# Vision tower prologue on one core: order of the first transfers, and which engine scales, splits and evicts the first blocks

## The edit

Blocks 1 and 2 are loaded straight after the first, without waiting for it, and the key and value weights for the folding are requested by ScalarE before its first split. ScalarE, no longer VectorE, scales the values, and applies the last step of the key folding (one activation with a scale and a bias for each half). ScalarE evicts the first block's results before it splits the third block. VectorE folds the local keys between the splits of blocks 0 and 1, splits block 2 of group 0 and block 0 of group 1, which GpSimd did before; GpSimd starts with block 2 of group 1.

```diff
--- before.py
+++ after.py
@@ -109,6 +109,7 @@
         rows = {n: sb("row_" + n, [P, C]) for n in KEPT_ROWS}
         gv_bias = sb("gv_bias", [P, 2])
         small = sb("small", [P, 16])
+        key_shift = sb("key_shift", [P, 2, 2])
         newton = sb("newton", [P, 2, 32])
         var = sb("var", [P, 32])
         gwv_fold = sb("gwv_fold", [P, 2, C])
@@ -252,6 +253,7 @@
         group_kept = sem("group_kept")
         patch_out = sem("patch_out")
         pre, pre_v = sem("pre"), sem("pre_v")
+        values_scaled, keys_shifted = sem("values_scaled"), sem("keys_shifted")
         cls_exp, cls_moved, cls_gathered = sem("cls_exp"), sem("cls_moved"), sem("cls_gathered")
         ffn_in, pad_zero = sem("ffn_in"), sem("pad_zero")
         h_in = [sem(f"h_in_{i}") for i in range(2)]
@@ -296,9 +298,9 @@
         DT = 10
 
         W_SPLIT = 5
-        WV_SCALED, GWV_SCALED = 2, 4
+        KEYS_FOLDED = (3, 8)
         PRE_SETUP = 9
-        SQ_DONE = GWV_SCALED + 5 + 2 + 5 + 4 + 3
+        SQ_DONE = 3 + 2 + 3 + 4 + 3
         QHAT_DONE = SQ_DONE + 1 + 1 + NR + 3
         GQ_DONE = QHAT_DONE + HEADS
         SETUP_V = GQ_DONE + 2
@@ -368,11 +370,8 @@
             def row(n, done):
                 sp.dma_start(rows[n][:, :], a[n].rearrange("(o c) -> o c", o=1).broadcast_to([P, C])).then_inc(done, 16)
 
-            load(0, 0)
-
-            sp.wait_ge(raw_in[0], RAW)
-            load(0, 1)
-            load(0, 2)
+            for j in range(NB):
+                load(0, j)
             weight(gwkv, "ga_wkv", class_in)
             row("ga_ln_kv_g", class_in)
             weight(router, "w_router", class_in)
@@ -458,12 +457,11 @@
             n += 2 + E
             assert n == MASKS
 
-            def split_lo(g, j, begun=None):
+            def split_lo(g, j):
 
                 c, n = BLKS[j]
 
-                if begun is None:
-                    begun = 2 * (NB * g + j - NB)
+                begun = 2 * (NB * g + j - NB - 2)
                 pool.wait_ge(lo_made, NB * g + j)
                 pool.wait_ge(hi_made, 2 * NB * g + 2 * j + 1)
                 pool.tensor_tensor(x_lo[:, 0:KFULL, c:c + n], x_raw[:, 0:KFULL, c:c + n],
@@ -477,8 +475,7 @@
                                   x_hi[END_LO:P, KFULL + 1, c:c + n].bitcast(F32), ALU.subtract).then_inc(lo_made, 1)
 
 
-            split_lo(0, 2, begun=0)
-            split_lo(1, 0, begun=2)
+            pool.wait_ge(lo_made, NB + 2)
             split_lo(1, 2)
 
 
@@ -657,18 +654,37 @@
                 if nxt:
                     front_keys(g + 1)
 
-            split_hi(0, 0)
             act.dma_start(col_vectors[:, :, :], a["cols"]).then_inc(fold_in, 16)
             act.dma_start(wkv[:, :, :], mpn(a["la_wkv"])).then_inc(fold_in, 16)
             act.dma_start(rows["la_ln_kv_g"][:, :],
                           a["la_ln_kv_g"].rearrange("(o c) -> o c", o=1).broadcast_to([P, C])).then_inc(fold_in, 16)
+            def scale_values(w, f, gn):
+                for m in range(2):
+                    act.activation(f[:, m, :], w[:, m, C:2 * C], ACT.Copy, scale=cols[gn][:, m:m + 1])\
+                        .then_inc(values_scaled, 1)
+
+            def shift_keys(b, f):
+                act.wait_ge(pre_v, KEYS_FOLDED[b])
+                for hc in range(2):
+                    act.activation(f[:, hc, :], f[:, hc, :], ACT.Identity, scale=SCALE, bias=key_shift[:, b, hc:hc + 1])\
+                        .then_inc(keys_shifted, 1)
+
+            split_hi(0, 0)
+            act.wait_ge(fold_in, 48)
+            scale_values(wkv, wv_fold, "la_ln_kv_g")
             split_hi(0, 1)
+            conv_move(0, 0, 0)
+            conv_move(0, 0, 1)
+            shift_keys(0, wk_fold)
             split_hi(0, 2)
-            for n in range(4):
-                conv_move(0, 0, n)
+            act.wait_ge(class_in, 48)
+            scale_values(gwkv, gwv_fold, "ga_ln_kv_g")
+            conv_move(0, 0, 2)
+            conv_move(0, 0, 3)
             split_hi(1, 0)
             conv_move(0, 0, 4)
             conv_move(0, 0, 5)
+            shift_keys(1, gwk_fold)
             split_hi(1, 1)
             split_hi(1, 2)
             conv_move(1, 1, 0)
@@ -823,6 +839,8 @@
 
             def query_keys(g):
 
+                if isinstance(g, int) and g == 0:
+                    pe.wait_ge(keys_shifted, 2)
                 pe.wait_ge(act_front, g * AF + 3)
                 pe.wait_ge(conv_moved, g * 2 * NB + 2 * NB)
                 for pair in ((0, 1), (2, 3)):
@@ -1030,6 +1048,7 @@
                 last.then_inc(pre, 1)
 
             def class_query_keys():
+                pe.wait_ge(keys_shifted, 4)
                 pe.wait_ge(pre_v, GQ_DONE)
                 for m in range(2):
                     for hc in range(2):
@@ -1098,10 +1117,10 @@
             for m in range(2):
                 last = pe.matmul(ps[:, 4, E:2 * E], mean_ones[:, :], router[:, m, :], start=(m == 0), stop=(m == 1))
             last.then_inc(pre, 1)
-            pe.wait_ge(pre_v, WV_SCALED)
+            pe.wait_ge(values_scaled, 2)
             value_means(0, wv_fold)
             conv_part(0, 2 * NPR + 6, 6)
-            pe.wait_ge(pre_v, GWV_SCALED)
+            pe.wait_ge(values_scaled, 4)
             value_means(1, gwv_fold)
             conv_part(0, 2 * NPR + 12, 3 * NPR - 18)
             pe.wait_ge(pre_v, SQ_DONE)
@@ -1326,8 +1345,6 @@
                               w_hi[:, KCH, :].bitcast(F32), ALU.add).then_inc(w_split, 1)
             def split_lo(g, j):
                 c, n = BLKS[j]
-                if g >= 1:
-                    dve.wait_ge(lo_made, NB * g + j)
                 dve.wait_ge(hi_made, 2 * NB * g + 2 * j + 1)
                 dve.tensor_tensor(x_lo[:, 0:KFULL, c:c + n], x_raw[:, 0:KFULL, c:c + n],
                                   x_hi[:, 0:KFULL, c:c + n].bitcast(F32), ALU.subtract)
@@ -1337,42 +1354,34 @@
                 dve.tensor_tensor(x_hi[END_LO:P, KFULL + 1, c:c + n], x_raw[END_LO:P, KFULL + 1, c:c + n],
                                   x_hi[END_LO:P, KFULL + 1, c:c + n].bitcast(F32), ALU.subtract).then_inc(lo_made, 1)
 
-            def scale_values(w, f, gn):
-                for m in range(2):
-                    first(dve.tensor_scalar(f[:, m, :], w[:, m, C:2 * C], cols[gn][:, m:m + 1], None, ALU.mult))
-
             def fold_keys(b, f, gn):
                 first(dve.tensor_tensor(f[:, :, :], ps[:, 6 + b, :].rearrange("p (h c) -> p h c", h=2),
                                         rows[gn][:, :].unsqueeze(1).broadcast_to([P, 2, C]), ALU.mult))
                 dve.wait_ge(pre_v, made)
                 first(dve.tensor_reduce(small[:, 0:2], f[:, :, :], AX_X, ALU.add))
                 dve.wait_ge(pre_v, made)
-                first(dve.tensor_scalar(small[:, 2:4], small[:, 0:2], -1.0 / C, None, ALU.mult))
-                dve.wait_ge(pre_v, made)
-                for hc in range(2):
-                    first(dve.tensor_scalar(f[:, hc, :], f[:, hc, :], small[:, 2 + hc:3 + hc], SCALE,
-                                            ALU.add, ALU.mult))
+                first(dve.tensor_scalar(key_shift[:, b, :], small[:, 0:2], -SCALE / C, None, ALU.mult))
 
             def center_values(b, f):
+                dve.wait_ge(values_scaled, 2 * b + 2)
                 first(dve.tensor_tensor(f[:, :, :], f[:, :, :],
                                         ps[:, 2 + b, 0:C].unsqueeze(1).broadcast_to([P, 2, C]), ALU.subtract))
 
             split_lo(0, 0)
             dve.wait_ge(masks_made, MASKS)
             dve.wait_ge(fold_in, 48)
-            scale_values(wkv, wv_fold, "la_ln_kv_g")
-            assert made == WV_SCALED
-            split_lo(0, 1)
-            dve.wait_ge(class_in, 48)
-            scale_values(gwkv, gwv_fold, "ga_ln_kv_g")
-            assert made == GWV_SCALED
             dve.wait_ge(pre, 1)
             fold_keys(0, wk_fold, "la_ln_kv_g")
+            assert made == KEYS_FOLDED[0]
+            split_lo(0, 1)
+            split_lo(0, 2)
+            dve.wait_ge(class_in, 48)
             dve.wait_ge(pre, 5)
             center_values(0, wv_fold)
             first(dve.tensor_copy(v_bias[:, :], ps[:, 4, 0:2]))
             dve.wait_ge(pre_v, made)
             fold_keys(1, gwk_fold, "ga_ln_kv_g")
+            assert made == KEYS_FOLDED[1]
             first(dve.tensor_copy(gv_bias[:, :], ps[:, 4, 2:4]))
             first(dve.tensor_copy(earlier_r[:, :], earlier[:, :]))
             first(dve.tensor_copy(same_seq_r[:, :], same_seq[:, :]))
@@ -1661,6 +1670,7 @@
                     front(g + 1, beside_front)
 
             class_norm()
+            split_lo(1, 0)
             for i in range(4, 2 * NB):
                 window_sums(0, 0, i)
             front(0, lambda: split_lo(1, 1))
```

## What the kernel has to compute

```python
# tokenizer: patch convolution as a matrix product, then local attention over 3x3 windows
pe = conv(pixel_values, conv_w, stride=14)                   # C = 256 channels, 12 x 12 patches an image
red = mean over each 3x3 window of pe                        # 16 windows an image
q = layernorm(red, la_ln_q) @ la_wq
k, v = layernorm(win, la_ln_kv_g, la_ln_kv_b) @ la_wkv       # 9 keys a window, 8 heads
local_out = red + softmax(q * C**-0.5 @ k) @ v @ proj + b
# one class token an image attends to the 16 windows with ga_wq, ga_wkv in the same way
cls_out = cls + softmax(gq * C**-0.5 @ gk) @ gv @ ga_proj + b
h = concat(cls_tok, local_out @ mod_w + mod_b, cls_out)      # 18 rows an image, 128 images
h = h + attention(layernorm(h))
h = h + moe_ffn(layernorm(h), w_router, w_fc, w_gate, w_proj)   # 16 experts, top 2
```

## Baseline

| what | value |
|---|---|
| time, median of 3 | 753.12 us (749.68 to 753.13) |
| the profiled execution | 750.3 us, span 748.8 us |
| TensorE busy | 672.0 us (90%) |
| VectorE busy | 499.8 us (67%) |
| ScalarE busy | 379.5 us (51%) |
| GpSimd busy | 293.6 us (39%) |
| first block of pixels landed, first convolution matmul | 11.3 us, 13.0 us |
| TensorE's longest waits before 70 us | 13.0 us (first data), 7.5 us (an eviction by ScalarE), 5.1 us (window sums by VectorE) |
| DMA engines' busy share, 0:5, 5:10, 10:15, 15:20 us | 0.58, 0.76, 0.51, 0.98 |

### Profiler output for the unedited kernel

How to read it: one execution, slowest core, us unless ns; L and a number is a source line. 1 busy time by engine, 2 the same in 40 slices (tenths; PEclk the granted TensorE clock), 3 DMA queues, 4 the chain that set the end, 5 groups by cost and what they waited for, 6 DMA issues and landing times.

```text
span 748.8 us, 15845 instructions
## 1 busy us (share of the span) xinstructions
PE 672.0 (90%) x5229; PEld 622.0 (83%) x5229; DVE 499.8 (67%) x1611; ACT 379.5 (51%) x785; POOL 293.6 (39%) x204
## 2 busy tenths in 40 slices
PE   3578899999999999999999999999998677079998
PEld 2578799999999999999999999999987555068877
DVE  3585667768686776868677686867776478861156
ACT  1244455655556565555656555555442554573343
POOL 2232535645535564553556455355300501340000
PEclk9799999999999999999999999999999988689999
DMA  6964071624426163442716344260022007400012
GB/s 197 261 197 125 2 195 26 183 76 121 132 64 189 26 177 79 117 132 65 190 28 174 82 114 132 64 193 13 1 69 60 19 17 196 142 1 1 0 45 83
DMA packets 56649, 74.67 MB, mean 100 GB/s; under 512 B 5203, under 2 KB 54055, under 8 KB 56615
## 3 DMA queue, kind: packets, MB, share of 16 engines
q1 hardware_dynamic: 55239, 72.80, 35.1%
q10 hardware_dynamic: 1376, 1.42, 0.7%
HBM read 69.34 MB, written 4.85 MB: 99 GB/s over the span
## 4 chain that ended last, share of the span: by engine, by line
PE 80%; DVE 10%; DMA 3%; ACT 3%; issue 2%; SPq 1%; POOL 1%; DVEq 0%
PE ps L794 29%; PE ps L951 9%; PE ps L981 9%; PE ps L943 5%; PE ps L1229 4%; PE ps L833 3%; DMA x_raw<-in_x 2%; PE ps L857 2%; PE ps L1272 2%; PE ps L820 2%; PE ps L846 2%; PE ps L1241 2%; PE ps L868 2%; PE ps L1147 1%; PE ps L1253 1%
## 5 line engine op out<-in xcount | busy, mean ns | idle before, releaser
L469 POOL TENSOR_TENSOR x_lo<-x_raw,x_hi 128x1512 fp32r<-128x1512 f32 (+1 forms) x45 | 157.0, 3488 | 258.1 <-DVE patch L1491 107.3
L794 PE MATMUL ps<-x_hi,w_hi 128*128 128x378 f32 (+1 forms) x564 | 177.5, 359 | 10.8 <-ACT pe_t L552 10.2
L794 PE MATMUL ps<-x_lo,w_hi 128*128 128x378 f32 (+1 forms) x376 | 129.2, 344 | 0.0
L794 PE MATMUL ps<-x_hi,w_lo 128*128 128x378 f32 (+1 forms) x376 | 128.7, 342 | 0.0
L794 PEld LDWEIGHTS ps<-x_hi,w_hi 128*128 128x128 f32 x564 | 104.1, 192 | 12.9 <-issue 8.9
L1587 DVE BATCH_NORM_STATS2 stats<-tok 126x6 f32<-126x256 f32 x160 | 63.1, 420 | 52.8 <-ACT tok L608 52.8
L951 PE MATMUL ps<-qk,pe_t 128*126 128x112 f32 x640 | 83.3, 273 | 0.0
L981 PE MATMUL ps<-spread,tok 126*128 126x112 f32 (+1 forms) x640 | 79.4, 279 | 2.8 <-DVE spread L1645 2.8
L981 PEld LDWEIGHTS ps<-spread,tok 126*128 126x128 f32 x640 | 75.4, 195 | 5.7 <-DVE spread L1645 5.6
L951 PEld LDWEIGHTS ps<-qk,pe_t 128*126 128x126 f32 x640 | 77.5, 191 | 0.0
L552 ACT ACTIVATE pe_t<-ps 128x378 f32<-128x378 f32 (+1 forms) x96 | 46.2, 482 | 57.8 <-PE ps L794 57.8
(11 more groups left out here) (295 smaller groups left out, 1210.4 us busy)
## 6 DMA issues: line engine op xcount, KB each, us to landing
x_raw<-in_x SPq DMA_DIRECT2D x32, 756.0 KB
x_raw<-in_x SPq DMA_DIRECT2D x16, 792.0 KB
x_raw<-in_x SPq DMA_DIRECT2D x64, 94.5 KB
x_raw<-in_x SPq DMA_DIRECT2D x32, 112.2 KB
x_raw<-in_x SPq DMA_DIRECT2D x32, 99.0 KB
h_rows<-tower_rows SPq DMA_DIRECT2D x18, 127.0 KB
out_rows<-y_rows SPq DMA_DIRECT2D x18, 126.0 KB
tower_rows<-patch SPq DMA_DIRECT2D x16, 129.0 KB
```

What stands on the lines that cost most here:

```text
L469: pool.tensor_tensor(x_lo[:, 0:KFULL, c:c + n], x_raw[:, 0:KFULL, c:c + n], x_hi[:, 0:KFULL, c:c + n].bitcast(F32), ALU.subtract).then_inc ...
L794: mm = pe.matmul(ps[:, m, 0:w], wt[:, k, P * m:P * m + P], xt[:, k, c:c + w], start=(i == 0), stop=(i == NPR - 1))
```

## Expected

The prologue's waits for transfers, ScalarE and VectorE were taken as the bound, then TensorE's pace, so savings should stay. 2.6 + 1.7 = 4.3 us, from 753.1 to 748.8 us, range 746.0 to 752.0.

## On the chip

Change in run time: -0.57%.

| what | before | after |
|---|---|---|
| time, median | 753.12 us | 748.44 us |
| lowest to highest | 749.32 to 754.06 us | 742.68 to 749.11 us |
| time, mean | 752.05 us | 746.95 us |
| ratio, 95% interval | | 0.9943 [0.9921, 0.9965] |
| the profiled execution | 750.3 us, span 748.8 us | 748.54 us, span 747.0 us |

The kernel became faster by 0.57%, 0.35 to 0.79%.

What follows compares the result with a forecast made beforehand.

Steps and rivals of the forecast that it cites:

- The early eviction: Prologue, second block's convolution: ScalarE evicts first, so it starts near 26.3 instead of 29.9 us; 3.6 us, 2.6 after the allowance.
- The allowance for shared DMA engines: Prologue: first block's transfer and convolution weights share DMA engines with later blocks and folded weights; about 1 us lost, an estimate.
- the feared landing at 20 us: Prologue, strongest opposite case: first block lands near 20 instead of 11.3 us; 8.7 lost, 5.3 saved, 756.5 us; slower 0.06.
- GpSimd's interference: VectorE's class-token chain beside GpSimd's split: some 4.6 us lost before; VectorE's own split costs about 2.9, net 1.7 saved.
- The key shift on ScalarE: Prologue: the key shift moved to ScalarE lies beside TensorE's convolution and adds nothing.

## Looking back

### Why the time came out near the forecast, and which steps were off

The prediction was 748.8 us and 4.3 us saved; measured were 748.44 us and a ratio of 0.9943 (0.9921 to 0.9965).

**The main cause** of the gain is that TensorE stands idle for less time in the first 60 us, because ScalarE and VectorE do their work in a new order and division; the new transfer order is not the cause. In the profiled pair TensorE's wait for the second block fell from 7.5 to 3.3 us and its wait for the window sums from 5.1 to 3.4 us; its idle time up to 540 us fell from 32.5 to 26.4 us, and from 120 to 540 us it was busy for 419.97 of the 420 us, so the saving stays. The changed kernel with the old transfer order kept the whole gain, with a ratio of 0.9935 (0.9904 to 0.9967), and the new transfer order put into the kernel before by itself gave 1.0002 (0.9975 to 1.0029).

How the gain is shared out among the parts is less sure. Putting back ScalarE's late evictions and GpSimd's two splits together brought TensorE's idle time back to 31.3 us, 4.9 of the 6.1 us; in time it cost 2.3 of 5.1 us by the means (746.95 to 749.29) and 1.1 of 4.3 us by the ratios (0.9943 to 0.9958). Putting only the scaling and the key shift back on VectorE raised the mean to 748.82 us, 1.9 us, of which 0.4 lie outside the profiled span. The intervals of these kernels (0.9940 to 0.9976 and 0.9935 to 0.9978) overlap with that of the changed one, so the shares in time stay open.

**The early eviction** was the first term: ScalarE no longer waits for the third block before it evicts the first, and the convolution of the second block was to start at 26.3 instead of 29.9 us (its terms, 22 for the transposes, 1.6 for the fold and 2.86 for the split, add up to 26.5). It started at 26.0. That it is kept far downstream, as the prediction assumed, is what the traces of the variants show: where the first block is evicted early the image stage's last convolution matmul starts at 539.9 to 542.6 us (five traces), where it is evicted late at 545.1 to 545.6 us (four). The trace of the kernel before, 543.4 us, is the exception, and its reason is the next point.

**The step left out** is TensorE's clock, a cost that the prediction put at nothing when it carried the early start to the end. In the profiled pair only 0.4 us of the 3.9 was left when the class token's mean was computed, 40.7 against 41.1 us. The granted clock was at half (1.2 GHz) for 10.2 us in both executions: in the one before from 22.6 to 32.8 us, and TensorE worked in only 2.9 of these; in the one after from 26.8 to 37.0 us, after its wait for the second block, with TensorE busy throughout. With filler matmuls in the wait the clock stayed at 1.0, and the same matmuls, from the start of that convolution to the class token's mean, took 9.8 instead of 14.7 us. So the low clock costs 4.9 us there. The Trainium skill's page "TensorE: Matmul & The Clock Gate", section "What's actually happening", says that the throttled clock is the default and that activity releases it; the trace agrees with the fall after a wait of 3.3 us. It also shows the half clock kept for 10.2 us of unbroken work.

It would be wrong, though, to conclude from the pair that the early start is worthless. It is the execution before that is untypical: its half clock lay mostly over idle time, and the matmuls from that convolution to the mean took 11.2 us. In the eight other traces without fillers they took 13.9 to 15.8 us, whether the eviction was early or late, so the clock takes about as much from either; the mean was computed at 40.2 to 41.7 us with the early eviction and at 42.9 to 43.6 us with the late one. Against the kernel before with only the transfers changed, the trace of the kernel before idled 1.7 us more up to 540 us, but did 9.4 instead of 16.2 us of work at half clock, where work takes twice its time, so that it lost 3.4 us less: together 1.7 us, and its last convolution matmul came 1.7 us earlier (543.4 against 545.1). So a single pair shows 1.8 us between spans where the timed means show 5.1.

**The allowance for shared DMA engines**, 1 us, was too large. The convolution weights did land at 12.3 instead of 11.1 us, and the chain that leads to the second block's start begins with them; but with the old transfer order in the changed kernel that start was at 25.8 instead of 26.0 us, so the delay cost it 0.2 us. The page "DMA: Bandwidth & Descriptors", section "Queues, rings and completion order", of the Trainium skill says that an engine takes turns between the queues it has work for; the trace fits for the weights, which came through ScalarE's queue beside the pixels in SyncE's. The first block, ahead of the other two in one queue, was not mixed with them: its split began at 11.6 instead of 11.3 us, and the feared landing at 20 us did not come.

**GpSimd's interference** was the second term, net 1.7 us. From the class token's mean to the turning of the window sums it took 9.1 us before (41.1 to 50.2) and 7.5 us after (40.7 to 48.2): 1.6 us. The mechanism came back with the cause: with GpSimd's splits put back alone, a step of 0.17 us took 3.35 us and the sums were turned at 49.4 us. The Trainium skill's page "SBUF — State Buffer", section "Terms", calls this the shared port pair, an exclusive lock held for a whole instruction; the trace agrees, for with late evictions and GpSimd's splits the step on VectorE ended at 44.29 + 3.36 = 47.65 us and GpSimd's subtraction at 44.03 + 3.59 = 47.62 us. In time this part alone was not resolved (0.9941 against 0.9943).

**The key shift on ScalarE** was said to lie beside TensorE's convolution and to add nothing. It added nothing, though it lay beside VectorE's split (23.2 to 24.1 us) and not beside the convolution. What the move is worth is in the first term, whose fold was reckoned without the shift: on VectorE it stands ahead of the split (0.62 us in the trace), and the convolution starts at 26.6 instead of 26.0 us.

So the total came out near partly by luck. The start of the second block's convolution and the second term were right within 0.3 us; the first term was kept small by an allowance of 1 us, of which 0.2 was needed. Between the idle time saved, 6.1 us, and the time gained, 5.1 us by the means and 4.3 by the ratio, lies another 1.0 to 1.8 us that the prediction did not reckon with. The half clock may be what takes them; the runs do not show it.

### What to carry to other kernels

Ask of each engine in a prologue what it waits for in program order while something that others need is ready behind it: an eviction that waits behind a load of later data can go ahead of it. Moving it brought the next block's convolution forward by 2.3 us here (28.3 to 26.0). When an idle gap of TensorE is shortened, look at the granted clock behind the gap, for a half clock that lay over idle time may come to lie over work, and then a single pair of traces shows little of what the timed means show. A subtraction on GpSimd beside a chain of tiny VectorE steps can hold the chain for a whole GpSimd instruction, here 3.4 us for a step of 0.17 us.

### What the runs showed of the hardware that was not expected

- After a wait of 3.3 us the clock was at half for 10.2 us although TensorE was busy in all of them (26.8 to 37.0 us); with late evictions it was at half over 13.6 us, 11.46 of them busy.
- 24 filler matmuls of 128x128 f32 filled 5.4 us at the full clock (48 instructions in the trace). The convolution behind them started 3.0 us later than without them, yet the class token's mean came 1.9 us earlier, since the clock gave 4.9 us back. With a second set of 30 fillers ahead of the window sums the kernel's time was about the same (mean 747.36 against 746.95 us).
- With late evictions and GpSimd's splits put back, three steps of VectorE's chain were stretched beside the three subtractions of GpSimd's split, and each ended within 0.03 us of one of them: 47.65, 48.81 and 49.92 us against 47.62, 48.79 and 49.89 us.
- Executions of one kernel lie several us apart (4.7 to 9.1 in sets of the kernel before), and those of the changed kernel at a lower mean granted clock are longer: after, 742.68 us at 0.972 and 748.54 us at 0.956.
